# Ten expert tiles inside the last two attention batches, and the last chunk of the output added by one accumulating transfer

## What was changed

Tiles 0 to 9 of the 79 expert tiles are computed between the items of batches 30 and 31, at fixed places, on one mixed PSUM bank; tiles 10 and 11 stand around the last turn of the attention. For that the expert weights and the first sorted rows are waited for after item 2 of batch 30. The ring and the buffers of the experts move to the stacks of batches 28 and 29. `out`'s last chunk is set to zero early, GpSimd starts adding results once 15 stores and that one have landed, and at the end, when all results have landed, it adds the last chunk of `x_res` in one accumulating transfer. GpSimd loads the rows of chunk g + 1 after it has issued the scatters of chunk g, not ahead of them. In the prologue VectorE leaves the statistics and the normalisation of chunk 6 and the mask of stack 3 to the start of batch 0.

```diff
+WOVEN = 10
+ROW_AT = (30, 2)
+WOVEN_AT = [(30, 4), (30, 7), (30, 10), (30, 13), (31, 1), (31, 4), (31, 7), (31, 10), (31, 12), (31, 14)]
...
+        mixed_bank = first_bank[1]
+
+        def row_bank(s):
+            return mixed_bank[:, 0:P] if s <= WOVEN else second_bank[s % 2][:, 0:P]
+
+        def gu_bank(s):
+            return first_bank[0] if s < WOVEN + 2 else first_bank[s % 2]
+
+        def h_bank(s):
+            return mixed_bank[:, P:P + F] if s < WOVEN else att_bank[s % 2][:, 0:F]
+
+        def y_bank(s):
+            return mixed_bank[:, P + F:P + F + D] if s < WOVEN else shared_bank[s % 2][:, 0:D]
...
-            sp.wait_ge(stacks_masked, SLOTS)
+            sp.wait_ge(stacks_masked, 3)
...
-            over_pairs(pair)
-
-
-
-            sp.wait_ge(second_out, ITEMS * (BATCHES - 1))
-            for b in range(2):
-                sp.wait_ge(sent[b], 16 * TILES // 2)
+            for i in range(PAIRS - 1):
+                pair(i, plain)
+
+
             by_tile = sorted_dram.rearrange("(s p) c -> s p c", p=P)
 
             def load_row(s):
@@ -429,13 +446,12 @@
                     sp.wait_ge(y_sent[s % 8], 16 * ((s - RING) // 8 + 1))
                 sp.dma_start(ring[:, s % RING, :], by_tile[s]).then_inc(row_loaded[s % RING], 16)
 
+            for b in range(2):
+                sp.wait_ge(sent[b], 16 * TILES // 2)
+            sp.wait_ge(second_out, ITEMS * (BATCHES - 2))
             for s in range(RING):
                 load_row(s)
-            for n in (BATCHES - 2, BATCHES - 1):
-
-                shared_wait_used(sp, [("sum", n, 0)], plain)
-                rows = slice((n % 2) * 2, (n % 2) * 2 + 2)
-                sp.dma_start(out_by_chunk[PAIRS - 1][:, rows, :], x_res[:, 2 * n:2 * n + 2, :]).then_inc(out_stored, 16)
+            pair(PAIRS - 1, plain)
             for s in range(RING, SORTED):
...
-                if g + 1 < PAIRS:
-                    load_send(g + 1)
...
+                if g + 1 < PAIRS:
+                    load_send(g + 1)
...
-            for n in (BATCHES - 4, BATCHES - 3, BATCHES - 2, BATCHES - 1):
+            for n in (BATCHES - 4, BATCHES - 3):
                 pool.wait_ge(stack_loaded[n % SLOTS], 96 * (n // SLOTS + 1))
             for e in under_parts:
                 load_expert_down(e)
-            pool.wait_ge(out_stored, 16 * (PAIRS + 1))
+            pool.wait_ge(out_stored, 16 * (PAIRS - 1))
+            pool.wait_ge(out_zeroed, 16)
...
+            for r in range(8):
+                pool.wait_ge(y_sent[r], 16 * ((SORTED - 1 - r) // 8 + 1))
+            shared_wait_used(pool, [("sum", BATCHES - 2, 0), ("sum", BATCHES - 1, 0)], plain)
+            pool.dma_start(out_by_chunk[PAIRS - 1], x_res[:, TILES - PT:TILES, :], accum_op=ALU.add).then_inc(last_stored, 16)
+            pool.wait_ge(last_stored, 16)
...
+            def expert_tile(s):
+                if s <= WOVEN:
+                    wait_count(act, h_turned, s)
+                    wait_count(act, y_out, s - 1)
+                if s + 1 < SORTED:
+                    take_row(s + 1)
+                take_tanh(s)
+                if s >= 1:
+                    take_h(s - 1)
+                if s == SORTED - 1:
+                    take_h(s)
...
+                    if (n, j) == (0, 2):
+                        act.dma_start(out_by_chunk[PAIRS - 1], blank[:, 0:D].unsqueeze(1).to_broadcast([P, PT, D])).then_inc(out_zeroed, 16)
+                    if (n, j - 1) == ROW_AT:
+                        take_row(0)
+                    if (n, j - 1) in WOVEN_AT:
+                        expert_tile(WOVEN_AT.index((n, j - 1)))
...
-            over_sorted(expert_tile)
+            take_att(BATCHES - 1, plain)
+            expert_tile(WOVEN)
+            expert_tile(WOVEN + 1)
+            take_back(BATCHES - 1, plain)
+            for s in range(WOVEN + 2, SORTED):
+                expert_tile(s)
 
...
+            def turn_row(s):
+                pe.wait_ge(row_loaded[s % RING], 16 * (s // RING + 1))
+                wait_count(pe, rowT_done, s if s <= WOVEN else s - 1)
+                nc.tensor.transpose(row_bank(s), ring[:, s % RING, 0:D], ident).then_inc(row_turned, 1)
+
+            def gate_up_rows(s):
+                wait_count(pe, rowT_done, s + 1)
+                if s == 0:
+                    pe.wait_ge(max_taken, UNITS * BATCHES)
+                elif s <= WOVEN + 2:
+                    pe.wait_ge(h_done, s)
+                else:
+                    pe.wait_ge(h_done, s - 1)
+                if s == WOVEN + 3:
+                    pe.wait_ge(e_hT_done, WOVEN)
+                    pe.wait_ge(y_done, WOVEN)
+                nc.tensor.matmul(gu_bank(s)[:, :], rowT[:, s % 2, :], gu_sb[:, bass.ds(experts[s] * (2 * F), 2 * F)],
+                                 start=True, stop=True).then_inc(gu_out, 1)
+
+            def turn_h(s):
+                pe.wait_ge(h_done, s + 1)
+                if s < WOVEN:
+                    wait_count(pe, e_hT_done, s)
+                elif s < WOVEN + 2:
+                    pe.wait_ge(att_taken, BATCHES - 1 + s % 2)
+                else:
+                    pe.wait_ge(e_hT_done, s - 1)
+                for f in range(2):
+                    last = nc.tensor.transpose(h_bank(s)[:, f * P:(f + 1) * P], e_h[:, s % 2, f * P:(f + 1) * P], ident)
+                last.then_inc(h_turned, 1)
+
+            def down(s):
+                pe.wait_ge(e_hT_done, s + 1)
+                if s < WOVEN:
+                    wait_count(pe, y_done, s)
+                elif s < WOVEN + 2:
+                    wait_last(pe, shared_used, [use for use, at in SHARED.items() if at >= len(SHARED) - 2], plain)
+                else:
+                    pe.wait_ge(y_done, s - 1)
+                for f in range(2):
+                    last = nc.tensor.matmul(y_bank(s), e_hT[:, s % 2, f * P:(f + 1) * P],
+                                            dn_sb[:, bass.ds(experts[s] * (2 * D) + f * D, D)], start=(f == 0), stop=(f == 1))
+                last.then_inc(y_out, 1)
+
+            def expert_tile(s):
+                if s <= WOVEN + 1:
+
+                    pe.wait_ge(rowT_done, min(s, WOVEN) + 1)
+                    wait_count(pe, e_hT_done, min(s - 1, WOVEN))
+                    wait_count(pe, y_done, s - 2)
+                if s + 1 < SORTED:
+                    turn_row(s + 1)
+                if s > WOVEN:
+                    gate_up_rows(s)
+                    if s + 1 < SORTED:
+                        load_expert(s + 1)
+                if s >= 1:
+                    turn_h(s - 1)
+                if s >= 2:
+                    down(s - 2)
+                if s <= WOVEN:
+
+                    gate_up_rows(s)
+                    load_expert(s + 1)
+                if s == SORTED - 1:
+                    turn_h(s)
+                    down(s - 1)
+                    down(s)
...
+                    if (n, j) == ROW_AT:
+                        pe.wait_ge(experts_loaded, 16 * 2 * EXPERTS)
+                        load_expert(0)
+                        turn_row(0)
+                    if (n, j) in WOVEN_AT:
+                        expert_tile(WOVEN_AT.index((n, j)))
...
+            expert_tile(WOVEN)
+            turn(BATCHES - 1, plain)
+            expert_tile(WOVEN + 1)
+            back(BATCHES - 1, plain)
+            sum_rest(BATCHES - 1, plain)
+            for s in range(WOVEN + 2, SORTED):
+                expert_tile(s)
...
+                if n == 0:
+                    take_stats(FIRST_CHUNKS)
+                    norm(FIRST_CHUNKS)
+                    mask_stack(3)
...
-            mask_stack(3)
             take_gate(0, 1, plain)
             take_up(0, 1, plain)
-            take_stats(FIRST_CHUNKS)
-            norm(FIRST_CHUNKS)
             max_of(1)
...
+            expert_tile(WOVEN)
             normalise(BATCHES - 1, plain)
-
-
-            def expert_tile(s):
-                wait_count(dve, e_tanh_done, s + 1)
-                wait_count(dve, h_done, s - 1)
-                nc.vector.scalar_tensor_tensor(e_gated[:, s % 2, :], e_th[:, s % 2, :], 1.0, first_bank[s % 2][:, 0:F], ALU.add, ALU.mult).then_inc(e_gated_done, 1)
-                wait_count(dve, e_gated_done, s + 1)
-                wait_count(dve, h_turned, s - 1)
-                nc.vector.tensor_tensor(e_h[:, s % 2, :], first_bank[s % 2][:, F:2 * F], e_gated[:, s % 2, :], ALU.mult).then_inc(h_done, 1)
-
-                def take_y(s):
-                    wait_count(dve, y_out, s + 1)
-                    if s >= 8:
-                        dve.wait_ge(y_sent[s % 8], s // 8 * 16)
-                    nc.vector.tensor_copy(e_y[:, s % 8, :], shared_bank[s % 2][:, 0:D]).then_inc(y_done, 1)
-
-                if s == 0:
-                    add_rest(BATCHES - 1, plain)
-                if s >= 2:
-                    take_y(s - 2)
-                if s == SORTED - 1:
-                    take_y(s - 1)
-                    take_y(s)
-
-            over_sorted(expert_tile)
```

(73 more changed lines are left out.)

## The computation

```python
x = L0_attn_x
xn = _layernorm(x, axis=-1)
# attention: 16 heads of 8, window 32
allowed = (col <= row) & (row - col < W)
attn = jax.nn.softmax(jnp.where(allowed[None, None], scores, -jnp.inf), axis=-1)
out = jnp.einsum('bhqk,bhkd->bhqd', attn, V)      # then @ Wo.T + bo
# shared and expert parts (E = 16, H = 128, F = 256, TOP_K = 1)
_, top_idx = jax.lax.top_k(logits, TOP_K)
scores = jax.nn.sigmoid(logits) * mask
masked_inputs = scores.T[:, :, None] * x[None, :, :]
gate_up = jnp.einsum('eth,ehf->etf', masked_inputs, gate_up_proj)
expert_out = jnp.einsum('etf,efh->eth', up * jax.nn.silu(gate), down_proj)
shared = jax.nn.silu(x @ w_gate.T) * (x @ w_up.T) @ w_down.T
# result
x + attention(xn) + (shared + expert_out.sum(axis=0))
```

## The kernel as it stood

| | before |
|---|---|
| median of three runs | 668.83 us (664.81 to 672.33) |
| profiled execution | 670.33 us |
| its span | 668.4 us |
| mean granted clock of TensorE | 0.958 |
| TensorE busy | 592.5 us (89%) |
| VectorE busy | 413.1 us (62%) |
| ScalarE busy | 371.7 us (56%) |
| GpSimd busy | 312.7 us (47%) |
| store of one chunk of 512 rows from x_res to out, issue to landing | 7.2 us (median of 15) |

### Its profile

One profiled execution on the slowest core, in us unless ns is written; L12 is line 12 of the kernel. 1 busy time (PEld: TensorE's weight loads), 2 busy tenths in 40 slices (PEclk: granted clock), 3 DMA queues, 4 the chain that ended last, 5 costly groups with the idle time before them and its releaser, 6 DMA issues.

```text
span 668.4 us, 23332 instructions
## 1 busy us (share of the span) xinstructions
PE 592.5 (89%) x9035; PEld 384.1 (57%) x9035; DVE 413.1 (62%) x1037; ACT 371.7 (56%) x999; POOL 312.7 (47%) x363
## 2 busy tenths in 40 slices
PE   3868799999989989998989999899998999999960
PEld 1545566666756555675656656557654666665630
DVE  5985656777676978756466564665423666665540
ACT  4524456756554646656656566565574555555530
POOL 6330011010130000447557575585761888888885
PEclk9677899999989999999999999998999999999995
DMA  7548974553625343466756666565551555555530
GB/s 190 135 111 187 235 181 98 114 116 67 136 54 102 58 78 67 102 142 145 153 130 148 144 138 143 130 146 120 137 162 48 65 72 70 70 66 72 70 32 0
DMA packets 114332, 74.13 MB, mean 111 GB/s; under 512 B 9777, under 2 KB 107057, under 8 KB 114225
## 3 DMA queue, kind: packets, MB, share of 16 engines
q1 hardware_dynamic: 82624, 43.36, 31.6%
q0 software_dynamic: 16752, 19.03, 15.6%
q10 hardware_dynamic: 14848, 10.25, 6.0%
HBM read 24.86 MB, written 22.77 MB: 71 GB/s over the span
## 4 chain that ended last, share of the span: by engine, by line
PE 38%; DVE 7%; DMA 6%; issue 4%; POOL 2%; ACT 1%; SPq 1%; POOLq 0%; DVEq 0%; ACTq 0%
PE bank L1027 6%; PE bank L866 6%; PE bank L845 6%; DMA out<-stack 4%; PE bank L818 4%; PE bank L1020 3%; PE bank L832 2%; POOL out L549 2%; PE bank L896 2%; DVE neg_max L1208 2%; PE bank L1011 2%; DMA stack<-parts 1%; PE bank L811 1%; PE bank L893 1%; PE bank L877 1%
## 5 line engine op out<-in xcount | busy, mean ns | idle before, releaser
L652 ACT ACTIVATE probs<-bank 128x320 f32<-128x320 f32 (+1 forms) x512 | 195.5, 411 | 138.3 <-PE bank L845 129.6
L549 POOL DMA_INDIRECT out<-stack x79 | 123.4, 1562 | 41.7 <-DVE stack L1339 23.6
L845 PE MATMUL bank<-stack 123*128 123x160 bf16 (+1 forms) x1024 | 136.1, 230 | 5.8 <-ACT probs L652 2.6
L845 PEld LDWEIGHTS bank<-stack 123*128 123x128 bf16 x1024 | 77.3, 99 | 95.9 <-issue 48.1
L1208 DVE TENSOR_REDUCE neg_max<-bank 128x8 f32<-128x512 f32 x128 | 87.7, 688 | 56.4 <-PE bank L832 55.8
L866 PE MATMUL bank<-probs,v_sb 128*18 128x160 f32 (+1 forms) x2048 | 114.3, 295 | 0.1
L1027 PE MATMUL bank<-gu_sb,stack 128*128 x158 | 80.9, 594 | 0.3 <-ACT stack L729 0.3
L497 POOL DMA_INDIRECT sorted_keep<-send,slot x64 | 64.5, 1008 | 27.7 <-issue 16.6
L477 POOL DMA_DIRECT2D send<-in_x x16 | 13.0, 812 | 128.9 <-DVE send_shift L1194 80.3
L461 POOL TENSOR_SCALAR var_eps<-moments 128x4 f32<-128x4 f32 x16 | 3.6, 228 | 142.7 <-DVE moments L1074 142.1
L832 PE MATMUL bank<-stack 120*32 120x64 bf16 x4096 | 59.8, 197 | 8.5 <-DVE neg_max L1208 6.1
(11 more groups left out here) (139 smaller groups left out, 990.5 us busy)
## 6 DMA issues: line engine op xcount, KB each, us to landing
stack<-dn_sb SPq DMA_DIRECT2D x96, 128.0 KB
stack<-parts SPq DMA_DIRECT2D x96, 128.0 KB
sorted_keep<-blank ACTq DMA_DIRECT2D x10, 528.0 KB, 9.1
stack<-sorted_keep SPq DMA_DIRECT2D x79, 66.0 KB, 2.1
x_res<-in_x SPq DMA_DIRECT2D x16, 256.0 KB, 4.8
send<-in_x POOLq DMA_DIRECT2D x16, 256.0 KB
gu_sb<-in_wgu POOLq DMA_DIRECT2D x16, 256.0 KB, 3.7
out<-x_res SPq DMA_DIRECT2D x15, 256.0 KB, 7.2
```

The lines of the kernel that those rows point to most:

```text
L549: nc.gpsimd.indirect_dma_start(out, bass.IndirectOffsetOnAxis(ring[:, s % RING, D:D + 1].bitcast(U32), 0), e_y[:, s % 8, :], None, bounds_ ...
L652: act.activation(probs[:, j % 4, :, 0:width], second_bank[j % 2][:, :].rearrange("p (u w) -> p u w", u=2)[:, :, 0:width], ACT.Exp).then_in ...
L845: last = nc.tensor.matmul(second_bank[j % 2][:, u * 256:u * 256 + width], stack[n % SLOTS][0:ROWS_K, h, 1, k0:k0 + P], stack[n % SLOTS][0: ...
```

## Forecast, written ahead of the run

The prediction took GpSimd's row of 79 additions to set the end. From 668.8 us it took 7 us for earlier additions, added 8 us for the last transfer and 2 us for the stall: 672 us, range 659 to 685 us.

## Measured

Slower: a run takes 5.7% more time than it did.

The changed kernel takes 706.48 us (median of 4 runs, 704.26 to 708.52), the kernel before 669.2 us in the same comparison. The ratio is 1.057, with a 95% interval of 1.053 to 1.061: 37 us slower. The profiled execution has a span of 706.1 us against 668.4 us.

The account below looks back on a forecast made before the run.

Parts of the forecast that it names:

- The end is set by GpSimd's 79 additions at 1.87 us each: Expert tiles: GpSimd's additions, one every 1.87 us, set the end; the change pays only by bringing them forward.
- a last addition 7 us earlier: End of GpSimd's additions: the last comes about 7 us earlier, 3 us of it from the prologue.
- The stall for the weights, put at 2 us: Batch 30: TensorE waits for all expert weights; GpSimd's later row loads take most of that away, 2 us left.
- a stall of 12 us: Batch 30, slower case: GpSimd's scatters don't get quicker, giving 683 us; slower by over 1% had chance 0.38.
- Ten woven tiles cost TensorE only their own 1.64 us each: Batches 30 and 31: ten tiles of 1.64 us between the items lengthen them by some 16 us.
- 3 us won in the prologue: Prologue: VectorE's 3.95 us normalisation and its wait leave the path to batch 0; 3 us counted of some 7.
- The last transfer, 8 us: End of kernel: the last chunk's accumulating transfer stands alone after all additions land, costing about 8 us.

## Looking back

### Why the prediction was wrong

The forecast was 672 us, between 659 and 685 us, with no clear change as the likeliest outcome. Measured were 706.48 us, 37 us above the kernel before and outside the range.

**The main cause** is that weaving the expert tiles into batch 30 makes TensorE wait there for expert weights that aren't in yet, and then run each tile as a loop that the items between don't cover. TensorE stood still for 19.6 us from 489.75 us on, "until DMA dn_sb<-in_wdn", and then took 4.2 to 4.3 us for a tile with its three items, where their sum without waits is 1.64 + 1.7 = 3.3 us. With no tile woven, all else as changed, the kernel took 684.49 us: 22 us of the 37 are gone. Making rows and weights arrive early (four of the sixteen chunks not sorted, so that their expert part is missing) gave 691.83 us, 14.7 us less; not weaving in that kernel gave 681.25 us, another 10.6 us less, with intervals that overlap a little.

These medians contain a spread of the batches ahead, which the profiles allow to be taken out. From the last matmuls by `wu` before batch 30 to the last addition it is 176.9 us in the kernel before and 205.4 us in the changed one. Of these 28.5 us, early data take away 22.3 us (183.1 us left), and leaving the weaving out as well takes away 7.0 us more (176.2 us). The rest of the difference of the spans, 37.7 us, is 2.5 us ahead of those matmuls and 6.7 us behind the start of the last addition.

- **The end is set by GpSimd's 79 additions at 1.87 us each: held.** The tail of the changed kernel runs at that pace too (690.63 to 692.49 us). It explains why weaving couldn't pay much. TensorE makes a tile in 1.64 us and GpSimd adds one in 1.87 us, so ten tiles made earlier save an estimated 10 x 0.23 = 2.3 us and a little of the pipeline's start. The prediction booked a last addition 7 us earlier, by setting the ninth and tenth results at batch 31's end plus ten tiles (509.3 + 16.4 = 525.7 us). That left out the way from TensorE to the addition: the first one of the kernel before comes at 515.71 us, 6.4 us behind batch 31's end. It also counted the prologue's 3 us in the 7, though the weaving alone already gives nearly 7 by that working. With early data, ten woven tiles left TensorE idle for 9.4 us ahead of its row turns; less the 2.3 us that makes an estimated 7.1 us, and weaving cost 7.0 us there. Six tiles, wider apart, gave no gain either: 682.86 us, beside 681.25 us without weaving. Their estimated saving of 1.4 us is too small for these runs to show.
- **The stall for the weights, put at 2 us: this step failed worst.** I had the row that showed the last weights issued until 497.9 us, and TensorE there at about 488 us. I named a stall of 12 us as the slower outcome, and then argued it away: loading the next rows later would save GpSimd 1 us per chunk. It saved nothing. GpSimd took 225.9 us for its scatters instead of 220.7 us: it now waits 58.2 us in all for rows that it asks for only after issuing four scatters, where before it waited 48.6 us for scatters to land and 5.4 us for rows. With the old order alone put back the kernel took 702.80 us, 3.7 us less, with intervals that overlap a little. The profile before had no row for a saving, so the stall should have stood in the sum with 497.9 + 4.1 - 488 = 14 us (4.1 us from the end of the last issue to the landing, as measured after). The weights then came 7.0 us later still and TensorE 2.5 us later: 18.5 us, where 19.6 us were measured. The weights are only the last to come: the first sorted rows, loaded from 499.41 us on, landed no earlier than about 503.5 us, so even with the weights in, TensorE would have stood still for an estimated 13 us.
- **Ten woven tiles cost TensorE only their own 1.64 us each: wrong.** The prediction put nothing for the waits between a tile's steps. In the woven stretch it stood idle for 0.9 to 1.7 us ahead of most tiles, at full clock too (granted 1.00 in the run with early data). There a tile waits for VectorE's copy of an older result, which stands behind ScalarE's tanh and VectorE's products of the current tile. In the turn looked at it ended 3.1 us after the multiplication by gate and up had started, and the next row turn came 0.2 us later. The last nine row turns of that stretch all start 0.20 to 0.26 us behind such a copy. With five items between two tiles instead of three, and six tiles, the idle time ahead of the row turns fell from 9.4 us to 1.9 us. The Trainium skill's page "Perfetto Trace Analysis", section Optimization Strategy, suggests interleaving stages with different limits, and says that the same gap recurring on the engine that should be full can mean too few buffers. No run here shows a gain for the first part. The trace agrees with the second, by the gap of 0.9 to 1.7 us that recurs ahead of most tiles; that the missing buffer is the PSUM bank is read from the program, and no run tried a second one, nor VectorE's copy ahead of the products.
- **3 us won in the prologue: wrong in sign.** Batch 0 started 1.4 us earlier, but its fifth item needs the moved work, and TensorE waited 2.66 us and 1.20 us for it. With the old prologue put back the kernel took 701.46 us: the move cost some 3 to 5 us, close to what these runs can tell apart. The profiles point the same way: the `wu` matmuls before batch 30 start at 484.57 and 484.71 us with the old prologue, and at 487.12 to 495.11 us in six profiles with the changed one. I had seen that the item needs it and still booked a gain.
- **The last transfer, 8 us: the mechanism held, and 8 us were close.** From the last addition to the end it is 13.6 us, where it was 6.9 us: 6.7 us. GpSimd issues it at 696.15 us, after the last addition has landed. The transfer itself landed 4.5 us after its issue, not the 7.2 us of a store of that size; the wait ahead of it makes up for part of that, so a part of the close figure is luck. The Trainium skill's "DMA: Bandwidth & Descriptors", section Rules for kernel authors, asks for that wait: an accumulating transfer reads and later writes its bytes, and another write between the two is lost. The trace shows what the wait costs: the last addition lands 2.67 us after its start, and GpSimd stands idle for 2.11 us where 0.3 us is the rule; that a transfer without it would lose sums wasn't tried.

What remains in the kernel with early data and no weaving is 681.25 us, 13 us above the kernel before. Its profile is 10.1 us longer: 3.8 us ahead of the `wu` matmuls, which are gone where the old prologue is put back (484.71 us against 484.57 us), and 7.0 us behind the start of the last addition, less 0.7 us between. The other 3 us are spread: the profiled runs took 680.29 and 670.33 us, the medians are 681.25 and 668.2 us.

### What to carry to other kernels

Before work is moved ahead of a stage's end, look up when its last input lands: a wait that was hidden behind the 18 us of two batches was paid in full once its consumer moved in front of them, and it held up all of TensorE's work behind it. Compare the pace of the stage that sets the end with that of the stage being helped: where GpSimd adds a tile in 1.87 us and TensorE makes one in 1.64 us, TensorE's head start is worth only the difference. And when a chain over several engines is woven into another loop, measure the chain's length, and put at least as much independent work between its steps.

### What the runs showed of the hardware

- Two longer waits of TensorE were followed by a lower granted clock. In the stall of 19.6 us the clock was 0.55 of full speed, and 0.85 on the mean over the 20 us behind it. A wait of 3.63 us in the kernel with no weaving was enough for the next two gate-and-up matmuls to take 1.92 us instead of 1.02 us.
- The clock early in the kernel varies between executions by enough to matter: 0.65 to 0.85 between 52 and 80 us in the kernels with the changed prologue, which are alike there. With 0.67 and 0.65 the first load of the scatters was issued at 276.5 and 275.3 us; with 0.71 to 0.85 at 271.2 to 272.3 us. With the old prologue the clock there was 0.80 and 0.85. Between 80 and 120 us it was 1.00 in both profiles with the old prologue and 0.91 to 0.96 in all six with the changed one. Why it stays low in some executions is open.
- In the changed kernel a load of rows of 256 KB issued by GpSimd right behind four scatters landed in 5.6 us on the median, a load of expert weights of the same size in 3.7 us. No run tells whether the scatters or the other transfers of the moment make the difference.
